# A graph layer on one core: the first pair's convolution in plain float32, its weights split later, and a last pair that ends by batch

### Which function is being tuned?

```python
h = relu(bn1(conv1d(xc, conv1_w, 0)))          # xc = x transposed, 1 tap
h = bn2(conv1d(h, conv2_w, 8))                 # 17 taps
x_conv = relu(h + xc).T
s = x @ w_se.T + b_se                          # 3 coordinates
dist = sq[:, :, None] + sq[:, None, :] - 2 * einsum('bnd,bmd->bnm', s, s)
A = exp(-dist) * mask
x_nmp = einsum('bnm,bmd->bnd', A, relu(x @ w_msg.T + b_msg))
gi = concat([x_conv, x_nmp]) @ w_ih.T + b_ih
gh = x @ w_hh.T + b_hh
r, z = sigmoid(gi_r + gh_r), sigmoid(gi_z + gh_z)
n = tanh(gi_n + r * gh_n)
out = layernorm(x + (1 - z) * n + z * x)
```

### Which lines change?

The first pair's nine products of conv2 take `phases` and the sums of taps as they are, in plain float32; the part A goes to the bank `ps_acc` in that pair. The sums get room of their own (in `att`, which the first pair leaves free, and in `staged`), and the split weights are made in the first pair for use from the second on. The products run in another order. ScalarE issues four small loads. In the middle pairs some instructions change places on all engines. In the last pair, gates, blend and layernorm go by batch and not by node half, the second batch's end in two quarters, with `end_normalise` on DVE.

```diff
             load_x0(0)
-            sp.dma_start(staged[:, W_CONV1, :], ...)
-            sp.dma_start(vec[:, :], vec_in)...
             load_x0(1)
-            sp.dma_start(wm[:, :], msg_in)...
-            sp.dma_start(msg_bias[:, :], msg_bias_in)...
             sp.dma_start(staged[:, W_ODD:W_EVEN, :], ...)
             sp.dma_start(staged[:, W_EVEN:IN_CONV, :], ...)
 ...
-            for h in range(2):
-                store(NP - 1, h)
+            sp.wait_ge(out_made, half(LAST, 0))
+            sp.dma_start(out[2 * LAST, :, :, :], o_nat[:, 0:NCH, :]).then_inc(out_stored[0], 16)
+            for e in range(2):
+                sp.wait_ge(end_out_made, e + 1)
+                sp.dma_start(out[2 * LAST + 1, :, 2 * e:2 * e + 2, :], ...)
 ...
 # TensorE
-            def product(dst, taps, tile):
+            def product(p, dst, taps, tile):
                 for j, w in enumerate(taps):
-                    last = weight_matmul(dst..., w, ph_hi[:, i, :, j:j + P], ph_lo[:, i, :, j:j + P], ...)
+                    first, final = j == 0, j == len(taps) - 1
+                    if p == 0:
+                        last = nc.tensor.matmul(out_pb, first_tile(w), phases[:, tile, :, j:j + P], start=first, stop=final)
+                    else:
+                        last = weight_matmul(out_pb, w, ph_hi[:, i, :, j:j + P], ph_lo[:, i, :, j:j + P], first, final)
 ...
+            def last_r(b):
+                ...
+                pe.wait_ge(xc_lo_made, half(LAST, 1))
+                pe.wait_ge(nmp_lo_made, batch(LAST, b))
+                last_gate(LAST_R[b], W_HH, last_xs, b, True, False)
+                last_gate(LAST_R[b], W_IH_X, last_xc, b, False, False)
+                last_gate(LAST_R[b], W_IH_NMP, last_nmp, b, False, True).then_inc(r_done, 1)
 ...
-            warm(7)
+            warm(11)
+            messages(0, 0)
             first_conv1(0)
-            messages(0, 0)
-            messages(0, 1)
             first_conv1(1)
-            warm(12)
-            turn_rows(0)
-            conv_a1(0)
-            conv_a2(0)
-            kernel_chunk(0, 0)
-            kernel_chunk(0, 1)
-            conv_ma(0)
+            messages(0, 1)
+            warm(4)
+            conv_mc(0)
+            conv_a1(0)
+            conv_a2(0)
+            conv_ma(0)
+            conv_c1(0)
+            turn_rows(0)
+            conv_mb(0)
+            kernel_chunk(0, 0)
+            kernel_chunk(0, 1)
 ...
+            conv_b1(LAST)
+            last_gh(1)
+            conv_b2(LAST)
+            neighbours(LAST, 1)
+            last_r(0)
+            last_gi(0)
+            last_z()
+            last_r(1)
+            last_gi(1)
+            last_turn_y()
+            end_z(0)
+            end_z(1)
+            end_turn_y(0)
+            end_turn_y(1)
 ...
 # ScalarE
+            act.dma_start(staged[:, W_CONV1, :], conv_in[:, W_CONV1, :]).then_inc(wconv1_loaded, 16)
+            act.dma_start(vec[:, :], vec_in).then_inc(vec_loaded, 16)
+            act.dma_start(wm[:, :], msg_in).then_inc(wmsg_loaded, 16)
+            act.dma_start(msg_bias[:, :], msg_bias_in).then_inc(bias_loaded, 16)
 ...
-            hi_phases(0, 0)
 ...
 # VectorE
-            lo_phases(0, 0)
 ...
-            lo_phases(0, 1)
 ...
-            lo_phases(0, 2)
 ...
+            last_blend_cand()
+            last_blend()
+            reset(LAST, 1)
+            candidate_in(LAST, 1)
+            statistics(LAST, 0)
+            aggregate(LAST, 0)
+            end_blend_cand(0)
+            end_blend_cand(1)
+            end_blend(0)
+            end_blend(1)
+            end_statistics(0)
+            end_aggregate(0)
+            end_statistics(1)
+            end_aggregate(1)
+            end_normalise(0)
+            end_normalise(1)
 ...
 # GpSimd
-            for h in range(2):
-                inverse_std(NP - 1, h)
+            last_difference(0)
+            last_difference(1)
+            inverse_std(LAST, 0)
+            end_inverse_std(0)
+            end_inverse_std(1)
```

More of the change, by code:

```diff
@@ L306, in every_other, with split_pair, first_tile, source @@
             return NCH * (p - 1) + c // 2 + 1
+        def split_pair(p):
+            return pair(p - 1)
+        def first_tile(w):
+            if w < IN_CONV:
+                return staged[:, w, :]
+            for g, first in (("MA", W_SS), ("MC", W_OS), ("MB", W_ES)):
+                if first <= w < first + TAP4:
+                    return first_sums[g][:, w - first, :]
+            return staged[:, w - W_SE + S_A, :] if w < W_SO else staged[:, w - W_SO + S_B, :]
+        def source(g):
+            return staged[:, GROUPS[g][1], :] if GROUPS[g][1] else first_sums[g]
         def slot(p, c):
@@ L522, in conv_a1 @@
             def conv_a1(p):
-                weights_ready(p, "A1")
-                pe.wait_ge(ph_lo_made[0], pair(p))
-                if p > 0:
+                ready(p, 0, ("A1",))
+                if p == 0:
+                    pe.wait_ge(h1_taken, half(0, 1))
+                else:
                     pe.wait_ge(y_made, half(p - 1, 0))
-                product(ps_ac[:, 0:Q], four(W_SE) + [W_16], I2)
+                product(p, ps_a(p)[:, 0:Q], four(W_SE) + [W_16], I2)
             def conv_a2(p):
-                weights_ready(p, "A2")
@@ L531, in conv_a2 @@
-                product(ps_ac[:, Q:H], four(W_SO), I3)
+                if p <= 1:
+                    ready(p, 0, ("A2",))
+                product(p, ps_a(p)[:, Q:H], four(W_SO), I3)
             def conv_ma(p):
-                weights_ready(p, "MA")
+                if p <= 1:
+                    ready(p, 0, ("MA",))
                 if p > 0:
                     pe.wait_ge(reset_made, half(p - 1, 0))
-                product(ps_ma[:, 0:Q], four(W_SS) + [W_16], I1).then_inc(ma_done, 1)
+                product(p, ps_ma[:, 0:Q], four(W_SS) + [W_16], I1).then_inc(ma_done, 1)
@@ L539, in conv_mc @@
             def conv_mc(p):
-                weights_ready(p, "MC")
-                pe.wait_ge(ph_lo_made[1], pair(p))
-                if p > 0:
[L543 to L549, removed]
+                ready(p, 1, ("MC",))
@@ L551, in conv_c2, with conv_c1 @@
+                if p == 0:
+                    pe.wait_ge(h1_taken, half(0, 0))
+                else:
+                    pe.wait_ge(reset_made, half(p - 1, 1))
+                product(p, ps_b[:, 0:Q], four(W_OS), I7).then_inc(mc_done, 1)
+            def conv_c1(p):
+                if p <= 1:
+                    ready(p, 1, ("C1",))
+                if p > 0:
+                    pe.wait_ge(a_part_made, pair(p))
+                product(p, ps_ac[:, 0:Q], four(W_ODD, 2), I8)
             def conv_c2(p):
-                weights_ready(p, "C2")
@@ L553, in conv_c2 @@
-                product(ps_ac[:, Q:H], four(W_ODD + 1, 2), I9).then_inc(c_done, 1)
+                if p <= 1:
+                    ready(p, 1, ("C2",))
+                product(p, ps_ac[:, Q:H], four(W_ODD + 1, 2), I9).then_inc(c_done, 1)
             def conv_mb(p):
-                weights_ready(p, "MB")
-                pe.wait_ge(ph_lo_made[2], pair(p))
+                ready(p, 2, ("MB",))
                 pe.wait_ge(main_made, pair(p))
-                product(ps_ma[:, 0:Q], four(W_ES) + [W_16], I4).then_inc(mb_done, 1)
+                product(p, ps_ma[:, 0:Q], four(W_ES) + [W_16], I4).then_inc(mb_done, 1)
@@ L561, in conv_b1 @@
             def conv_b1(p):
-                weights_ready(p, "B1")
+                if p <= 1:
+                    ready(p, 2, ("B1",))
                 pe.wait_ge(c_part_made, pair(p))
-                product(ps_b[:, 0:Q], four(W_EVEN, 2) + [W_16], I5)
+                product(p, ps_b[:, 0:Q], four(W_EVEN, 2) + [W_16], I5)
             def conv_b2(p):
-                weights_ready(p, "B2")
-                product(ps_b[:, Q:H], four(W_EVEN + 1, 2), I6).then_inc(b_done, 1)
+                if p <= 1:
+                    ready(p, 2, ("B2",))
@@ L570, in neighbours @@
+                product(p, ps_b[:, Q:H], four(W_EVEN + 1, 2), I6).then_inc(b_done, 1)
             def neighbours(p, b):
                 if b == 0:
-                    if p > 0:
+                    if p == 0:
+                        pe.wait_ge(a_part_made, pair(0))
+                    else:
                         pe.wait_ge(out_made, half(p - 1, 0))
@@ L628, in gates, with last_gate @@
                 weight_matmul(PS_Z[h], W_IH_NMP + 1, *nmp, False, True).then_inc(z_done, 1)
+            def last_gate(dst, i, tile, b, start, stop):
+                hi, lo = tile
+                return weight_matmul(est(dst), i, of_pair(hi, b), of_pair(lo, b), start, stop)
+            last_xs = (x_hi[:, LAST % 2, :], x_lo[:, LAST % 2, :])
+            last_xc = tuple(a[:, :, :].rearrange("p e n -> p (e n)") for a in (xc_hi, xc_lo))
+            last_nmp = tuple(a[:, :, :].rearrange("p e n -> p (e n)") for a in (nmp_hi, nmp_lo))
@@ new lines, in last_gh @@
+            def last_gh(b):
+                if b == 0:
```

(272 more changed lines are left out.)

438 lines of the change are left out of this document (249 added, 189 removed).

### Where does the old version spend its time?

The page is one execution under the profiler, slowest core; times in us unless marked ns, Lnnn a source line. Parts: engine busy times, 40 slices in busy tenths (PEclk is TensorE's granted clock), DMA queues, the critical chain, the costliest instruction groups (busy, mean ns, idle before and its releaser), DMA issues.

```text
span 337.9 us, 5571 instructions
## 1 busy us (share of the span) xinstructions
PE 322.9 (96%) x1929; PEld 282.0 (83%) x1929; DVE 253.5 (75%) x478; ACT 212.9 (63%) x390; POOL 172.6 (51%) x245
## 2 busy tenths in 40 slices
PE   8699999999999999999999999999999999999960
PEld 5588878998899988999889988999889998898850
DVE  1799959977796778877697668877698767977462
ACT  3757438593776937586585937668375947667243
POOL 4423581482935835475744927367455738246003
PEclk9979999999999999999999999999999999999995
DMA  6800640064002530064000630035200440002001
GB/s 181 346 2 2 240 144 1 3 217 157 0 0 80 172 126 0 0 193 181 3 0 11 233 132 3 0 133 153 89 3 0 157 155 0 2 1 65 0 0 62
DMA packets 11931, 27.42 MB, mean 81 GB/s; under 512 B 896, under 2 KB 9472, under 8 KB 9856
## 3 DMA queue, kind: packets, MB, share of 16 engines
q1 hardware_dynamic: 11904, 27.08, 23.1%
HBM read 22.88 MB, written 4.19 MB: 80 GB/s over the span
## 4 chain that ended last, share of the span: by engine, by line
PE 90%; DVE 3%; DMA 2%; ACT 2%; issue 1%; SPq 1%; POOL 1%; ACTq 0%; POOLq 0%; DVEq 0%
PE ps_ac L431 6%; PE ps_ac L433 6%; PE ps_ac L432 6%; PE ps_b L431 5%; PE ps_b L433 5%; PE ps_b L432 5%; PE ps_ma L431 5%; PE ps_ma L433 5%; PE ps_ma L432 4%; PE ps_acc L431 4%; PE ps_acc L433 4%; PE ps_acc L432 4%; PE ps_dist L504 4%; PE ps_misc L431 4%; PE ps_misc L433 4%; PE ps_misc L432 4%
## 5 line engine op out<-in xcount | busy, mean ns | idle before, releaser
L781 ACT ACTIVATE ps_dist<-ps_dist 128x512 f32<-128x512 f32 x64 | 36.4, 579 | 30.7 <-PE ps_dist L504 29.7
L1366 POOL TENSOR_TENSOR att_lo<-att,att_hi 128x512 fp32r<-128x512 f32 x28 | 36.2, 1293 | 12.0 <-ACT att_hi L789 12.0
L431 PE MATMUL ps_ac<-ph_hi,w_hi 128*128 128x256 f32 x136 | 39.8, 293 | 1.9 <-DVE ph_lo L1051 1.9
L433 PE MATMUL ps_ac<-ph_hi,w_lo 128*128 128x256 f32 x136 | 39.4, 289 | 0.0
L432 PE MATMUL ps_ac<-ph_lo,w_hi 128*128 128x256 f32 x136 | 39.1, 288 | 0.0
L1359 POOL TENSOR_TENSOR x_lo<-x,x_hi 128x512 fp32r<-128x512 f32 x10 | 13.3, 1332 | 31.9 <-ACT x_hi L719 31.9
L433 PE MATMUL ps_b<-ph_hi,w_lo 128*128 128x256 f32 x104 | 29.5, 283 | 0.0
L431 PE MATMUL ps_b<-ph_hi,w_hi 128*128 128x256 f32 x104 | 29.4, 283 | 0.0
L432 PE MATMUL ps_b<-ph_lo,w_hi 128*128 128x256 f32 x104 | 29.4, 283 | 0.0
L1376 POOL TENSOR_TENSOR conv_part<-x,a_part 128x512 f32<-128x512 f32 x12 | 16.5, 1374 | 24.7 <-DVE a_part L1060 20.0
L803 ACT ACTIVATE xc_hi<-ps_b 128x512 fp32r<-128x512 f32 x8 | 4.8, 601 | 38.2 <-DVE ps_b L1086 38.2
(11 more groups left out here) (243 smaller groups left out, 1093.5 us busy)
## 6 DMA issues: line engine op xcount, KB each, us to landing
mask<-in_maskT SPq DMA_DIRECT2D x16, 1024.0 KB, 4.8
out_dram<-staged SPq DMA_DIRECT2D x16, 256.0 KB, 2.2
x<-in_xT SPq DMA_DIRECT2D x5, 512.0 KB, 4.5
staged<-in_xT SPq DMA_DIRECT2D x2, 512.0 KB, 3.7
staged<-in_conv SPq DMA_DIRECT2D x1, 576.0 KB, 7.3
staged<-in_gate SPq DMA_DIRECT2D x1, 576.0 KB, 3.6
x<-in_xT SPq DMA_DIRECT2D x2, 256.0 KB, 3.5
staged<-in_conv SPq DMA_DIRECT2D x1, 512.0 KB, 6.4
```

Of the source, the lines that this page charges most:

```text
L431: nc.tensor.matmul(dst, lhs_hi, rhs_hi, start=start, stop=False)
L433: return nc.tensor.matmul(dst, lhs_lo, rhs_hi, start=False, stop=stop)
L781: nc.scalar.activation(ps_dist[:, c % 2, :], ps_dist[:, c % 2, :], ACT.Exp, scale=-1.0).then_inc(kern_made, 1)
L1366: tt(att_lo[:, k, :], att[:, c // 2 % 2, :], att_hi[:, k, :].bitcast(F32), ALU.subtract).then_inc(even_att_lo_made, 1)
```

### How fast was the old version?

| | before |
|---|---|
| time, median of 3 runs | 338.93 us (337.76 to 339.02) |
| the profiled execution's own time | 339.67 us |
| its span in the profile | 337.9 us |
| TensorE matmul (PE) busy | 322.9 us, 96% |
| weight loads (PEld) busy | 282.0 us, 83% |
| VectorE (DVE) busy | 253.5 us, 75% |
| ScalarE (ACT) busy | 212.9 us, 63% |
| GpSimd (POOL) busy | 172.6 us, 51% |
| share of the chain that ended last: PE | 90% |
| mean granted TensorE clock | 0.985 of full |

### Did it help?

New time over old: 0.9942, so faster.

The changed kernel takes 337.12 us, the median of 20 executions (334.51 to 339.15), against 339.12 us before (337.16 to 340.14). The ratio is 0.9942, with a 95% interval of 0.9923 to 0.9962: 2.0 us faster, where 6 us were forecast.

A forecast was written before the change was run, and what follows sets the result against it. TensorE was taken to set the time, hardly idling from 16 to 324.8 us. From 338.9 us, start and first pair -1.7, tail -4.6, last pair +1.3 gave about 334; predicted 333 us, range 329 to 336.5.

The forecast's parts named there:

- Start: First pair: tap loads issued about 2 us sooner, conv2 starting near 10 us instead of after 15.4 us; 5.5 us saved.
- Clock: Early stretch of the first pair: the dip of TensorE's clock (0.79) was expected to recur.
- Price of plain float32: First pair's conv2: 0.43 us per tap against 0.36 us split; forty taps cost 2.8 us more.
- Stalls in the first pair: First pair: DVE must keep pace with an earlier TensorE, despite losing three `ph_lo`; stalls of about 1 us.
- The first pair as a whole: First pair's added matmul work (2.8 us) and stalls (about 1 us); net with the start about -1.7 us.
- Middle pairs: Middle pairs: TensorE hardly idles there, so their new order moves nothing that can be counted on.
- The forecast's way to be slower: ScalarE and DVE, splitting later, hold up pair 1 and last gates by 9 us or so: about 341 us; slower, chance 0.04.
- Tail: After the last matmul, taken to end at 324.8 us: 13.1 us falls to about 8.5 us; 4.6 saved.
- Given back in the last pair: Last pair: gates no longer cover the wait for `xc_lo` with their state product; about 1.3 us given back.

The follow-up runs named there:

- the run with `vec` late: Changed kernel with ScalarE's four loads reordered, `wm` and its bias first, conv1's weight and `vec` behind them: 339.34 us, ratio 1.0018 to the kernel before.

### Why was the prediction wrong at the start and right in most other terms?

The prediction gave 333 us and a range of 329 to 336.5 us; the median is 337.12 us. Main cause: the change issues both loads of taps 2 us sooner, and with that the small load `wm` (66 KB, the weights of the messages), which TensorE's first work after its warm-up waits for, shares the DMA engines with 1.1 MB of taps. In one traced execution (338.40 us) it lands 7.55 us after its issue (3.9 us before the change), TensorE idles 3.1 us, its clock falls to 1.2 GHz for a while, and conv2 starts at 15.7 us, no sooner than the 15.5 us of before; in the median execution it starts near 14.5 us by estimate. With only `wm` and its bias issued by SyncE ahead of the taps the kernel took 333.34 us, 3.8 us less.

Point by point:

- Start. The prediction followed the chain of before, whose start was the load of taps and the sums made of them, and put conv2's start near 10 us, 5.5 us saved. This is the step that failed. It did not ask what else the earlier taps meet, nor what stands first on TensorE in the new order: the messages, and for them `wm`. The start was 15.7 us in the execution of 338.40 us and 11.9 us in the one of 334.51 us, so about 1 us was saved in the median; with `wm` ahead of the taps it was 11.25 us, 4.3 us saved.
- Clock. The prediction expected the dip of before (0.79 from 16 to 24 us) to recur. Among the traces of the new order a dip at the start stands only in the four with long waits of TensorE for a load, of 2.0, 3.1, 3.5 and 4.3 us (0.79 from 8 to 16 us in the execution of 338.40 us, 1.00 in the one of 334.51 us). With nine more warm-up matmuls in that idle time and `wm` still late (6.5 us after its issue in the trace) the kernel took 335.82 us: by the medians the clock is about 1.3 us of the 3.8, and the rest is put down to the late landing.
- Price of plain float32. 2.8 us were put down for 40 taps, at 0.43 against 0.36 us. The trace has 3.89 us for nine taps, 0.432 us each: 2.9 us. Right.
- Stalls in the first pair. About 1 us was expected; in both traces of the change TensorE's only recorded wait between conv2's start and the gates is 0.6 us for a masked chunk on VectorE. Right in kind, and 0.4 us too high.
- The first pair as a whole. From conv2's start to the first gates it takes 30.7 us in both traces of the change, and 28.5 us before: 2.2 us more, where 3.8 were forecast. The 28.5 us hold the dip, in which a matmul takes 0.21 instead of 0.12 us from 17.1 to 20.3 us:

```profile
16.84 0.12 PE ps_ac L431
16.96 0.14 PE ps_ac L432
17.10 0.21 PE ps_ac L433
```

  Those fifteen matmuls cost about 1.5 us more than at full clock (an estimate from these rows), and without them the first pair pays 3.7 us, as forecast. Only a sooner start can repay what it pays: with the last pair put back to its old order, and the late `wm` in place, the kernel took 340.33 us, 1.0 us more than before.
- Middle pairs. Nothing was expected of them, and a pair takes 39.0 us in both kernels. The forecast's way to be slower, ScalarE and VectorE holding up the pairs behind the first, did not occur: TensorE has no recorded wait between the first pair and the tail.
- Tail. The prediction read 324.8 us as the end of the last gate matmul. That row is only where the chain of waits leaves TensorE: it is the last matmul of r, and three of n's input and three of z follow in the timeline of before, the last at 325.77 us. The tail was 12.1 us and not 13.1. It fell to 7.9 us (8.5 forecast), 4.2 us saved.
- Given back in the last pair. 1.3 us were put down for a wait on `xc_lo`, the low part of the convolution's result. TensorE shows no such wait. From the pair's first distance chunk to its last gate matmul are 35.7 us (289.06 to 324.77) against 35.1 (290.69 to 325.77): 0.6 us, of which the turn of y that now stands between the gates is about 0.4. Tail and last pair together give 3.6 us by the traces and 3.2 us by the run with the old last pair; 3.3 were forecast, but from a tail read 1 us too long and a wait that is not there.

That the run with `wm` ahead of the taps took 333.34 us, almost the 333 forecast, is in part luck: the start saved 4.3 us and not 5.5, the first pair paid 2.2 us and not 3.8 because the dip was gone, and the two misses nearly cancel (2.1 us saved, 1.7 forecast).

That a second issuing engine would not shield `wm` could have been read beforehand. The Trainium skill, page "DMA: Bandwidth & Descriptors", section "Issuing engines are not separate DMA queues", says that loads of several issuing engines run on the same 16 DMA engines and interleave, and that a second issuer saves only issue time. The runs here agree: 66 KB took 7.1 us behind the taps from SyncE, 5.5 to 7.55 us beside them from ScalarE, and 3.2 to 3.5 us ahead of them from either. The Trainium skill, same page, section "Queues, rings and completion order", says that an engine takes turns between queues a packet at a time; by that rule each packet of a small load on its own queue can wait behind a packet of the large one, but no run here resolves single packets of the two queues.

What stays open: why `wm` lands at 7.15 us in one execution of the same kernel and at 9.28 in another, the other loads being issued within 0.1 us of the same times. The clock does not tell the whole loss either: with `wm` issued behind the taps, four of ten executions took 338.76 to 339.04 us at a mean clock of 0.997, as long as those in which it fell, and none of the four was traced.

### What carries over to other kernels?

Before bringing a large load forward, list the small ones that the first work waits for, and keep them ahead of it in time; a second issuing engine does not make a small load pass a large one. Price an idle stretch at the start of TensorE twice, for the wait and for the matmuls at half clock that may follow it (2.1 and 1.7 us in one execution here), and read the size of a start from several executions: the one trace at hand may be the best of twenty.

And where the chain of waits leaves an engine is not where that engine's work ends; look in the timeline for what still follows.

### What did the runs show of the hardware that was not expected?

- A load of 7 KB (`vec`), issued at 2.24 us beside the taps, took 7.6 us to land; issued at 1.2 us, ahead of them, 3.2 to 3.7 us, as long as the 66 KB of `wm` issued ahead of them (3.2 to 3.5 us). Here the size hardly counted; what was in flight did.
- The same program, with the same order of issues, had 66 KB land in 5.5 us in one execution and in 7.55 us in another.
- A wait of 1.0 us for `wm` left the granted clock at 1.00; waits of 2.0, 3.1 and 3.5 us came with one of 0.79 from 8 to 16 us. With 4.3 us of idle time later on (the run with `vec` late) the clock was 0.81 in the next stretch:

```profile
16.00:24.00 8.00, 8.00 (x31) 6.71 (x30) 4.17 (x8) 3.06 (x6) 4.08 (x8) 0.81 0.00 0
```
